# Weights, x and biases laid out on the host with their columns on partitions; encode and fold in one block; attend's end reordered

**Profiler page.** One profiled execution on the slowest core, in us unless ns is written; L12 is line 12 of the kernel. 1 busy time (PEld: TensorE's weight loads), 2 busy tenths in 40 slices (PEclk: granted clock), 3 DMA queues, 4 the chain that ended last, 5 costly groups with the idle time before them and its releaser, 6 DMA issues. The chain is left out here.

```text
span 1481.0 us, 27968 instructions
## 1 busy us (share of the span) xinstructions
PE 1363.7 (92%) x10097; PEld 1263.4 (85%) x10097; DVE 1038.2 (70%) x1872; ACT 874.9 (59%) x1524; POOL 272.8 (18%) x163
## 2 busy tenths in 40 slices
PE   6899989999999999999779999999999985999887
PEld 5799978999999999999778998898888874888775
DVE  5711037889888888888653355669889877799982
ACT  3432337778678777766443345677767774657544
POOL 2500012346227426233211001000100000000000
PEclk9999999999999999999889999999999997999998
DMA  7233320222124114421568458869997874844301
GB/s 240 87 118 117 128 85 21 94 100 99 57 93 162 57 57 142 147 80 57 171 119 210 126 137 232 217 177 288 274 255 221 262 264 158 289 164 171 122 7 57
DMA packets 81314, 217.00 MB, mean 147 GB/s; under 512 B 7584, under 2 KB 14048, under 8 KB 77152
## 3 DMA queue, kind: packets, MB, share of 16 engines
q1 hardware_dynamic: 73952, 174.18, 33.5%
q0 software_dynamic: 7296, 41.95, 13.3%
HBM read 131.69 MB, written 84.41 MB: 146 GB/s over the span
## 5 line engine op out<-in xcount | busy, mean ns | idle before, releaser
L67 PE MATMUL bank<-T_then_woT_then_measT_hi,fold_then_intT_hi 128*128 x768 | 220.7, 287 | 8.9 <-DVE fold_then_intT_lo L978 5.9
L68 PE MATMUL bank<-T_then_woT_then_measT_lo,fold_then_intT_hi 128*128 x768 | 217.8, 284 | 0.0
L69 PE MATMUL bank<-T_then_woT_then_measT_hi,fold_then_intT_lo 128*128 x768 | 217.8, 284 | 0.0
L67 PE MATMUL bank<-q_then_out_parts,T_then_woT_then_measT_hi 128*128 128x256 f32 x512 | 150.5, 294 | 19.1 <-DMA q_then_out_parts<-attended 9.6
L67 PEld LDWEIGHTS bank<-T_then_woT_then_measT_hi,fold_then_intT_hi 128*128 128x128 f32 x768 | 147.8, 193 | 13.0 <-issue 6.5
L67 PE MATMUL bank<-fold_then_intT_hi,attn_hi 128*128 128x512 f32 x384 | 150.3, 391 | 2.2 <-DVE attn_lo L1532 2.2
L68 PE MATMUL bank<-fold_then_intT_lo,attn_hi 128*128 128x512 f32 x384 | 149.6, 390 | 0.0
L69 PE MATMUL bank<-fold_then_intT_hi,attn_lo 128*128 128x512 f32 x384 | 149.5, 389 | 0.0
L68 PEld LDWEIGHTS bank<-T_then_woT_then_measT_lo,fold_then_intT_hi 128*128 128x128 f32 x768 | 148.0, 193 | 0.0
L69 PEld LDWEIGHTS bank<-T_then_woT_then_measT_hi,fold_then_intT_lo 128*128 128x128 f32 x768 | 147.9, 193 | 0.0
L69 PE MATMUL bank<-q_then_out_parts,T_then_woT_then_measT_lo 128*128 128x256 f32 x512 | 146.6, 286 | 0.0
(11 more groups left out here) (251 smaller groups left out, 3697.4 us busy)
## 6 DMA issues: line engine op xcount, KB each, us to landing
attended<-oT_split SPq DMA_DIRECT2D x17, 2048.0 KB, 7.2
q_then_out_parts<-attended POOLq DMA_DIRECT2D x64, 512.0 KB, 8.8
states<-z_out SPq DMA_DIRECT2D x32, 768.0 KB, 4.4
carry<-states SPq DMA_DIRECT2D x34, 512.0 KB, 5.4
folded_weights<-fold_out SPq DMA_DIRECT2D x32, 384.0 KB, 2.3
carry<-folded_weights SPq DMA_DIRECT2D x32, 384.0 KB, 4.6
_of_others_then_products<-states SPq DMA_DIRECT2D x34, 256.0 KB, 6.1
cosines_of_pairs<-cosines SPq DMA_DIRECT2D x34, 256.0 KB, 2.8
```

The source lines that it names most:

```text
L67: nc.tensor.matmul(out, lh, rh, start=first, stop=False)
L68: nc.tensor.matmul(out, lh, rl, start=False, stop=False)
L69: return nc.tensor.matmul(out, ll, rh, start=False, stop=last)
```

**Starting point.**

| what | us |
|---|---|
| median of 3 runs | 1485.35 |
| the profiled execution | 1482.85 |
| its span | 1481.0 |
| TensorE busy (matmul) | 1363.7 (92%) |
| TensorE weight loads | 1263.4 (85%) |
| VectorE busy | 1038.2 (70%) |
| ScalarE busy | 874.9 (59%) |
| GpSimd busy | 272.8 (18%) |
| mean granted TensorE clock | 0.971 |

**Reference program.**

```python
def enc(W1, b1, g, be, W2, b2):                       # once for r, once for i
    h = gelu(_ln(x @ W1.T + b1, g, be))
    return (h @ W2.T + b2).reshape(B, N, D)
sr, si = enc(er_...), enc(ei_...)
qr = heads(sr @ Wq_r.T + bq_r)                        # qi, kr, ki, vr, vi alike
ar = einsum('bhnd,bhmd->bhnm', qr, kr) + einsum('bhnd,bhmd->bhnm', qi, ki)
ai = einsum('bhnd,bhmd->bhnm', qi, kr) - einsum('bhnd,bhmd->bhnm', qr, ki)
w = softmax(sqrt(ar**2 + ai**2 + 1e-8) * HD**-0.5)
attn_r = einsum('bhnm,bhmd->bhnd', w, vr)... @ Wo_r.T + bo_r      # attn_i alike
R = einsum('bnd,ned->bne', attn_r, int_Wr) - einsum('bnd,ned->bne', attn_i, int_Wi)
I = einsum('bnd,ned->bne', attn_r, int_Wi) + einsum('bnd,ned->bne', attn_i, int_Wr)
f = cos(phase between states i and j) * strength      # per pair and column
sup_r, sup_i = sums over i, j of f * R_j, f * I_j, divided by their norm
mr, mi = complex product of sup with meas_Mr, meas_Mi
out = gelu(_ln(sqrt(mr**2 + mi**2) @ post_W.T + post_b, post_g, post_be))
```

**Patch.** The host code of kernel() now hands every matrix over transposed, in the order in which the chip reads it, and the biases as columns. On the chip the pieces are split from SBUF in large instructions, and there are no transposes of weights or of x. Encode and fold share one block. Behind attend's loop, Wo is split before the last softmax, the low parts on GpSimd, the first attended block goes to a buffer of its own, and the second is loaded inside the block; the first differences of int_W are taken there too. The bias product takes high and low columns of b2 side by side (8 columns, two products for three), and one product with a pair of stacked identities adds them and turns them.

```diff
+def laid_out(inputs):
+    def turned(m):
+        return m.T.reshape(m.shape[1] // P, P, m.shape[0]).transpose(1, 0, 2)
+    of = {
+        "x": turned(np.asarray(inputs["r_x"])),
...
+        "W2": np.stack([w(f"e{s}_W2").reshape(N, KD, P, HID).transpose(0, 2, 1, 3) for s in sides]),
...
+        "Wo": np.stack([turned(w(f"Wo_{s}")) for s in sides], 1),
+        "int_W": np.stack([np.stack([turned(w(f"int_W{s}")[n]) for s in sides], 1) for n in range(N)]),
...
 # encode and fold, TensorE
-            for j, (k, q) in enumerate(XJ):
-                    mm = nc.tensor.transpose(ps[:, t * P:(t + 1) * P], x_rows[:, 4 * q + t, k * P:(k + 1) * P],
-                                             const.ident[:])
...
-            def turns(ri, c):
-                pe.wait_ge(s_rows[ri], (c + 1) * 16 * NP)
-                for i in range(NP):
-
-                    at_least(pe, s_tlo, turns_before(ri, c) - NP + i + 1)
-                    for k in range(KD):
-                        mm = nc.tensor.transpose(banks[TB + i][:, k * P:(k + 1) * P], rows[:, ri, i, k * P:(k + 1) * P],
-                                                 const.ident[:])
-                    mm.then_inc(s_tf, 1)
...
+            def bias_product(ri, c):
+
+                pe.wait_ge(s_b2, 1)
+                at_least(pe, s_brow, 2 * c + ri)
+                for k in range(KD):
+                    for w in wT:
+                        mm = nc.tensor.matmul(banks[BB][0:2 * N, 0:FOLD], b2T[:, ri * KD + k].rearrange("p s n -> p (s n)"), w[:, ri, k],
+                                              start=k == 0 and w is wT[0], stop=k == KD - 1 and w is wT[1])
+                mm.then_inc(s_bf, 1)
...
+            for t in range(TILES):
+                pe.wait_ge(s_xlo, 3 if t < TILES // 2 else len(XJ))
+                for k in range(KI):
+                    mm = three(nc, banks[t][:], [v[:, k, t * P:(t + 1) * P] for v in xT],
+                               [v[:, k * RI * HID:(k + 1) * RI * HID] for v in w1T], k == 0, k == KI - 1)
+                mm.then_inc(s_hd, 1)
+            pe.wait_ge(s_add, TILES)
             with pe.Fori(0, KD - 1) as c:
-                turns(1, c)
                 folds(0, c)
-                turns(0, c + 1)
                 folds(1, c)
...
 # encode and fold, ScalarE
-            folds(0, 0)
-            for t in range(TILES):
+            def gelu(t):
                 act.wait_ge(s_ln, t + 1)
                 nc.scalar.activation(h[:, t], h[:, t], ACT.Gelu).then_inc(s_h, 1)
...
+            folds(0, 0, in_first)
+            proj_hi(0, 1)
+            folds(1, 0, gelu)
 # attend, GpSimd
             seam.load_out(pool, o_dram, 0)
+            for i in range(len(WO)):
+                pool.wait_ge(s_whi, i + 1)
+                raw, hi, lo = wo_piece(i)
+                nc.gpsimd.tensor_tensor(lo, raw, f32(hi), ALU.subtract).then_inc(s_wlo, 1)
+            pool.wait_ge(freed["dve"], done(n_j - 1, STEPS - 1, "dve"))
+            pool.wait_ge(seam.s_oin, 16 * RI * HC)
+            pool.wait_ge(s_out, 16 * (STEPS - NQ + 4))
+            seam.load_out(pool, o_dram, 1)
             expand(STEPS)
 # attend, TensorE
-            for j, (ri, m) in enumerate(WJ):
...
-                for k in range(KD):
-                    mm = nc.tensor.transpose(banks[j % 4][:, k * P:(k + 1) * P], carry.wo_rows[:, ri, m, k * P:(k + 1) * P], const.ident[:])
-                mm.then_inc(s_wtf, 1)
...
+            pe.wait_ge(s_wlo, len(WO))
             pe.wait_ge(seam.s_oin, 16 * RI * HC)
-            first_step(range(4))
+            first_step(range(5))
             weighted_sum(STEPS, 0, last_take)
-            first_step(range(4, len(WJ)))
+            first_step(range(5, len(WJ)))
 # interact, TensorE (ScalarE and VectorE split pieces of two k-chunks from SBUF instead)
-            def turn(j0, j, m, src):
...
-                    mm = nc.tensor.transpose(ps[:, k * P:(k + 1) * P], src[:, m, k * P:(k + 1) * P], const.ident[:])
...
-                    if q == 1 and n:
-                        for t in BESIDE[j]:
-                            turn_int(n, t)
-                    at_least(pe, s_ahi0, s * n_a + j - ZB + 1)
...
-                product(s - 1, {g: g for g in range(4)} if s == STEPS - 1 else {})
-            turn_meas(4)
-            turn_meas(5)
-            product(STEPS - 1, {2: 6, 3: 7})
+                product(s - 1)
+            product(STEPS - 1)
 # measure, TensorE
-            pe.wait_ge(shared.s_post, 16)
-            turn_post(0)
-            turn_post(1)
             pe.wait_ge(s_const, 3)
             superpose(0, 0)
             superpose(0, 1)
-            turn_post(2)
-            turn_post(3)
-            pe.wait_ge(s_tlo, 2)
```

More of the change, by code:

```diff
@@ L106, in load_folded, with stage_encode_fold @@
                      .rearrange("a p k f -> (a p) (k f)")).then_inc(self.s_in[i % self.SLOTS], 16)
[L109 to L127, removed]
+def stage_encode_fold(nc, const, carry, hT, banks, x, w1, b1, g1, be1, W2, proj, biases, biasT, bias_cols, c_dram):
     with ExitStack() as ctx:
@@ L148, in stage_encode @@
[L148 to L156, removed]
-        block = E(nc.Block())
[L160 to L174, removed]
-                for i in range(NP):
[L176 to L179, removed]
@@ L226, in _ @@
[L226 to L238, removed]
@@ L315, in stage_fold, with split_of @@
         n_f = len(FJ)
-        TB, BB, FB, NFB = 0, 3, 4, 4
-        turns_before = lambda ri, c: (2 * c + ri) * NP
+        TB, NTB, BB, FB, NFB = 0, 3, 3, 4, 4
         folds_before = lambda ri, c: (2 * c + ri) * n_f
+        def split_of(piece):
+            if piece == "w1":
+                return w1_raw, w1T
+            q, k = piece
+            cols = slice(q * HALF, (q + 1) * HALF)
+            return x_raw[:, k, cols], [v[:, k, cols] for v in xT]
         block = E(nc.Block())
@@ L323, in _, with load_w2 @@
         def _(sp):
+            def load_w2(ri, n):
+                sp.dma_start(w2_raw[:, ri, n * KD:(n + 1) * KD], W2[ri, n]).then_inc(s_w2[ri][n], 16)
             def load(ri, c):
-                wait_apart(sp, s_tf, turns_before(ri, c) - (RI - 1) * NP)
-                for i in range(NP):
-                    sp.dma_start(rows[:, ri, i, :], proj[ri][i][bass.ds(c * P, P), :]).then_inc(s_rows[ri], 16)
+                if not isinstance(c, int):
+                    wait_apart(sp, s_plo, 2 * c + ri - 1)
+                src = proj[c, ri] if isinstance(c, int) else proj[bass.ds(c, 1), ri].rearrange("a p k f -> (a p) k f")
+                sp.dma_start(raw[:, ri], src).then_inc(s_raw[ri], 16)
             def stores(ri, c):
@@ L335, in stores @@
                                  stage[:, n % STAGES].rearrange("p k f -> p (k f)")).then_inc(s_stored[n % STAGES], 16)
+            sp.dma_start(x_raw[:, :, 0:HALF], x[:, :, 0:HALF]).then_inc(s_x[0], 16)
+            sp.dma_start(w1_raw, w1).then_inc(s_x[0], 16)
+            sp.dma_start(x_raw[:, :, HALF:], x[:, :, HALF:]).then_inc(s_x[1], 16)
+            for ri in range(RI):
+                sp.dma_start(b1b[:, ri], b1[ri].partition_broadcast(P)).then_inc(s_bias, 16)
+            sp.dma_start(biasT[:], biases).then_inc(s_bias, 16)
+            load_w2(0, 0)
+            load(0, 0)
+            for n in range(1, N):
+                load_w2(0, n)
+            load(1, 0)
+            for t, v in ((g1b, g1), (be1b, be1)):
+                for ri in range(RI):
+                    sp.dma_start(t[:, ri], v[ri].partition_broadcast(P)).then_inc(s_vec, 16)
+            sp.dma_start(w2_raw[:, 1].rearrange("p (n k) f -> p n k f", n=N), W2[1].rearrange("n p k f -> p n k f")).then_inc(s_w2[1][0], 16)
             with sp.Fori(0, KD - 1) as c:
@@ L358, in _ @@
+            for ri in range(RI):
+                for n in range(N):
+                    pool.wait_ge(s_w2hi, ri * N + n + 1)
+                    rows = slice(n * KD, (n + 1) * KD)
+                    nc.gpsimd.tensor_tensor(w2[1][:, ri, rows], w2_raw[:, ri, rows], f32(w2[0][:, ri, rows]),
+                                            ALU.subtract).then_inc(s_w2lo, 1)
+            pool.wait_ge(s_vec, 16 * 2 * RI)
             for t in range(TILES):
                 pool.wait_ge(s_scaled, t + 1)
-                nc.gpsimd.tensor_tensor(h[:, t], h[:, t], enc.be1[:], ALU.add).then_inc(s_ln, 1)
+                nc.gpsimd.tensor_tensor(h[:, t], h[:, t], be1b[:], ALU.add).then_inc(s_ln, 1)
@@ L381, in folds @@
+            def folds(ri, c, last=False):
+                pe.wait_ge(s_plo, 2 * c + ri + 1)
+                for j, (n, kh) in enumerate(FJ):
+                    if kh == 0:
+                        pe.wait_ge(s_w2lo, ri * N + n + 1)
+                    if j == 4:
+                        bias_product(ri, c)
+                    if j == 6 and last:
+                        turn_bias()
                     pe.wait_ge(s_fout, folds_before(ri, c) + j + 1)
@@ L425, in _ @@
[L425 removed]
+            folds(1, KD - 1, last=True)
         @block.scalar
```

(178 more changed lines are left out.)

579 lines of the change are left out of this document (228 added, 351 removed).

**After the run.** The edit saved 2.7% of the run time.

The changed kernel takes 1445.06 us (median of 4 runs, 1444.81 to 1445.6) against 1484.98 us before (1484.55 to 1486.58) in the same runs: ratio 0.9731, 95% interval [0.9719, 0.9743]. It is 39.9 us faster, where 74 us were forecast. In the profiled executions the span fell from 1481.0 to 1443.4 us, by 37.6 us. TensorE's busy time fell by 40.5 us (1363.7 to 1323.2), VectorE's by 14.4 us (1038.2 to 1023.8), and the mean granted clock from 0.971 to 0.966.

What follows compares the result with a forecast made beforehand. The prediction took TensorE, busy 92% of the span, to bound most of the kernel. Removed TensorE work 30, start 14, joint to attend 4, attend's end 20 and measure 6 sum to 74 us, so 1411 us, range 1390 to 1435.

Steps and rivals of the forecast that it cites:

- The fold's transposes: In the fold, eight transpose groups leave busy TensorE, at 1.22 us each: 9.8 us gained.
- The start: Start and first fold: transposes of x and W1, block change and eviction wait go, splits take some back: 14 us.
- the bias products: Bias products on TensorE fall from 96 to 64, at 0.18 us each: 5.6 us gained.
- the joint to attend: Between fold and attend: turning the biases and the split that opens attend give about 4 us together.
- The turn of the biases: Ahead of attend: counted as a gain, about 4 us together with the split that opens attend.
- Interact: Interact stage: 192 transposes for four blocks leave TensorE, 19.5 us, of which 15 were counted.
- the discount: In interact, 19.5 us counted as 15, since some steps are nearly as full on VectorE, which keeps its hi/lo subtractions.
- The end of attend: Behind attend's loop: earlier Wo split, five products before the weighted sum, own output buffer, no Wo transposes: 20 us.
- the danger in GpSimd's subtractions delaying its own loads: At attend's end: GpSimd's subtractions may hold back the loads GpSimd issues; no size given.
- The joint to measure: Ahead of post_W's transposes: 17.0 us idle mostly stays; with the measurement weights' transposes, 6 us gained.
- The other side: At the joints, new dependences stall TensorE and lower its clock longer than the transposes took: 1490 us; slower, chance 0.02.

**Why the prediction was right in direction and wrong in size.**

The kernel became 39.9 us faster (1484.98 to 1445.06 us), not 74. The main cause of the gain is work taken off TensorE, and off its waits, in the first 200 us, where its queue sets the pace: attend's first product starts 23.9 us earlier (190.4, not 214.3). By the traces (37.6 us shorter, 74 forecast) the shortfall is 19.0 us at the end of attend, 10.9 in interact and 9.5 ahead of attend, and measure gave 2.6 more than forecast. Its main cause is that behind the first 200 us TensorE did not set the pace in the stretches that lost transposes: the splits of ScalarE and VectorE, a mask and a load did.

**The fold's transposes: right.** They were priced at 1.22 us for each of eight groups, 9.8 us. With 96 idle transposes put back there the changed kernel took 1456.21 us, 11.2 us more.

**The start, the bias products and the joint to attend: 33.4 us forecast with the fold's transposes, 23.9 came.** The 14 us for the start came about as forecast: the fold's first product started 9.5 us earlier, though two of the eight groups of transposes are part of that, and the 6.1 us wait for ScalarE's evictions went. So did the bias products (5.6 us in the sum, 5.8 by its own price of 0.18 us; 0.72 us for each of eight chunks came). The step that failed is the turn of the biases, which the sum had, with the split that opens attend, as a gain of about 4 us. It became a loss: 24 f32 products now add the high and low halves of the folded biases and turn them. The trace shows 48 passes in 6.9 us, and then products at half pace; before, 24 transposes took 1.6 us. With transposes in the place of the 24 products the turn took 1.65 us and attend started 7.8 us earlier; the total fell to 1440.62 us, a gain that its scatter (1437.8 to 1445.56) does not secure. The split that opens attend gave nothing (TensorE waited 5.6 us for it, 4.9 before). The granted clock of 170 to 180 us was 0.78 in the changed kernel (0.50 from 178.6 to 182.3), and products behind the small ones started 0.32 us apart, the pace of the 1.2 GHz level, before they went back to 0.17. The Trainium skill, TensorE: Matmul & The Clock Gate, "Wait — 56ns, not 53.3ns?", gives N ÷ 1.2 GHz between starts at the low level and N ÷ 2.4 GHz + 2.5 ns at the high one, from which 0.320 and 0.163 us are estimates for 384 columns. The trace agrees on the low level (0.32) and is slower at the high one (0.174); the measurement decides.

**Interact: 15 us forecast for its 192 transposes. 144 of them (11.2 us) stand between the first and the last product with int_W, and 0.3 us came there.** The step that failed is the discount: it said that some steps are nearly as full on VectorE and took 4.5 us off for it. In fact the splits set the length of the three steps that take in new weights. With 144 idle transposes put back (14.7 us of work) the kernel took 1450.48 us, only 5.4 us more; with the splits of those steps left out it took 1431.38 us, 13.7 us less. State 3's first product took 19.9 us before, 18.9 after, 18.6 with the transposes back and 13.9 without the splits. So these transposes were worth some 5 us, and even that did not show: the three steps together gained 3.8 us, while the step behind state 3's went from 15.0 to 17.4 us and TensorE's wait for VectorE ahead of the last products from 2.2 to 7.4. The splits of these states are not what took it back: with them left out the 7.4 us wait stayed, and the longer step came one step later (16.9 us for 13.7). What did, the new order of the instructions or the pieces' size, stays open.

**The end of attend: 20 us forecast, and 3.8 for the first state's int_W, whose transposes stand there; 4.8 came (8.2 at the end, less 3.4 in the loop).** The split of Wo ahead of the last softmax worked: from the last scores to the weighted sum went from 21.9 us (711.3 to 733.2) to 15.5 (690.8 to 706.3). Behind the first products with Wo 18.4 us had passed, of which 6.6 are left. This is the earlier load of the second attended block more than the first state's 48 transposes: before, TensorE was through with them and still waited 4.2 us for that block, whose loads had gone out at 743.95 and now go out at 692.7. No run has the one without the other. But from the start of the weighted sum to the end of the first products with Wo it went from 9.3 to 18.8 us. VectorE's first difference of int_W was put ahead of the last outputs, and it waited 11.3 us for its load while TensorE's banks filled. With the difference behind the outputs the kernel took 1440.07 us, 5.0 us less, and the weighted sum 6.4 us, not 13.9. The Trainium skill, PSUM — Partial Sum Buffer, "Engine vs sequencer instructions", calls the queues of ScalarE, VectorE and GpSimd "strict FIFO". The trace agrees, as nothing ran on VectorE in those 11.3 us. The step that failed looked for the danger in GpSimd's subtractions delaying its own loads. Those ended at 690.6, before its loads could go (692.7). The rest of the hole is other engines' work: a mask of 5.6 us on GpSimd, and 8.5 us (with the difference late) until the next block's ScalarE evicts. Of the loop's 3.4 us, 2.5 lie in two steps, each taken from the transposes of its outputs to those of the next: the one behind the first chunk's end (32.1 us for 30.9), which no run explains, and the last (31.6 for 30.2), in which ScalarE's splits of Wo now stand between the evictions.

**The joint to measure: 6 us forecast, 8.6 came, for another reason.** The prediction gave the 17.0 us of idle TensorE to ScalarE's and VectorE's tail, "which stays", and a few us to transposes. The tail was what shrank. SyncE issued the load of post_W ahead of a store of cosines, and ScalarE waited 6.95 us for that store. The load in turn had waited 7.7 us in SyncE's queue for TensorE's last transposes of the measurement weights. With only that load moved behind the store, the kernel before took 1478.26 us for 1485.06, and TensorE's idle time fell from 17.0 to 11.0 us (in the changed kernel 12.2 us are left at that joint). So 6.8 us, as much as a sixth of the 39.9, were to be had by the order of two transfers, without the new layout. What the layout alone would have given there, with the old order, no run shows.

**The other side** (joints that stall, 1490 us) did not win, but its mechanism took part of the gain: a new wait at attend's end cost 5.0 us. What the other new waits cost is not shown.

**What to carry to other kernels.**

Price removed work by the stretch it stands in, and test that price with idle instructions: 96 idle transposes cost 11.2 us in the fold and 144 cost 5.4 us in interact. Before an instruction that needs a load is moved up in an in-order queue, ask when the load lands and who needs what stands behind it. A trick that replaces a transpose by a small f32 product, and an order of transfers on one queue, each need a price of their own: in the traces here the first cost 7.8 us up to attend's start, and undoing the second took 6.8 us off the time.

**What the runs showed of the hardware that was not expected.**

- A product of two f32 operands, 8 rows by 128 columns by 4, shows as two passes, which start 0.11 us apart until 175.6 us and 0.21 us apart behind that (48 passes in 6.9 us); transposes of the same 8 rows start 0.06 us apart (24 in 1.65 us).
- The granted clock fell at such small products although the timeline shows no gap between them: 0.79 from 171.7 to 178.6 us and 0.50 from there to 182.3, against 1.00 in 170 to 180 us with transposes in their place.
- A store of 256 KB issued 0.43 us behind a load of 1 MB on the same queue released its waiter only at 1240.0, 6.2 us after its issue at 1233.78; the median of such stores between 1200 and 1260 us landed 2.1 us after its issue.
